# Attention results laid out by tokens and added up by VectorE, with four of eight query products placed inside the result blocks

### What is the reference?

```python
# x: (8, 512, 128) float32; H = 8 heads of 128; 9 experts of width 352, the best 2 of each token
xn = layernorm(x)
q = xn @ Wq + bq + positions          # 8 heads
k = xn @ Wk + bk + positions          # one, shared by the heads
v = xn @ Wv + bv
p_h = softmax(causal(q_h @ k.T / sqrt(128)))
x = x + concat_h(p_h @ v) @ Wo        # = x + sum_h p_h @ (v @ Wo_h)
n = layernorm(x)
x = x + sum_e weight(n, e) * ((silu(n @ Wg_e) * (n @ Wu_e)) @ Wd_e)
```

### What does the change do?

The probabilities stay undivided. A block of results is now made by tokens (the transposed probabilities are the weights, the folded values the moving side), each head for itself; VectorE scales it by the inverse sums and adds it to x, 128 columns at a time. The value bias is made as a row for all partitions and added to x once in a sequence. The copy with the bias on ScalarE, the transposes back and the add of 512 columns are gone. The query product of head s+3 is placed between the third and the fourth block of results in slots 1 to 4; before, slots 1 to 5 began with that of head s+2. Slot 1 still begins with that of head 3.

```diff
-            def attend(b, h, first):
-                pe.wait_ge(act_pT, 32 * b + 4 * h + 3)
...
-                q3 = (QT - 1) * 128
-                for kt in range(QT - 1):
-                    pe.matmul(o_bank[:, kt * 128:q3], vw[:, kt, h * D:(h + 1) * D],
-                              pT[:, h % 2, kt, kt * 128:q3], start=(h == 0 and kt == 0),
-                              stop=False)
-                pe.wait_ge(act_pT, 32 * b + 4 * h + 4)
-                for kt in range(QT):
-                    last = pe.matmul(o_bank[:, q3:], vw[:, kt, h * D:(h + 1) * D],
-                                     pT[:, h % 2, kt, q3:], start=False,
-                                     stop=(h == H - 1 and kt == QT - 1))
-                last.then_inc(pe_av, 1)
+            def attend(b, h, q0, q1):
+                if q0 == 0:
...
+                        pe.wait_ge(dve_acc, 32 * b + 4 * h)
+                for qt in range(q0, q1):
+                    pe.wait_ge(act_pT, 32 * b + 4 * h + qt + 1)
+                    for kt in range(qt + 1):
+                        last = pe.matmul(o_bank[:, qt * D:(qt + 1) * D],
+                                         pT[:, h % 2, kt, qt * 128:(qt + 1) * 128],
+                                         vw[:, kt, h * D:(h + 1) * D], start=(kt == 0), stop=(kt == qt))
+                if q1 == QT:
+                    last.then_inc(pe_av, 1)
...
-                pe.wait_ge(dve_pn, n + 1)
+                pe.wait_ge(act_p, n + 1)
...
             def body(b, first, last, odd):            # TensorE
...
-                    if 0 < s < H - 2:
-                        queries(b, s + 2)
+                    if s == 1:
+                        queries(b, 3)
...
-                        attend(*prev, first or s == 0)
+                        attend(*prev, 0, QT - 1)
+                        if 1 <= s < H - 3:
+                            queries(b, s + 3)
+                        attend(*prev, QT - 1, QT)
...
-                    if not first and s == 1:
-                        residual(b - 1, True)
...
-            def normalise(b, h):
-                def inverse(q0, q1):
-                    dve.wait_ge(act_p, 32 * b + 4 * h + q1)
-                    count["n"] += 1
-                    dve.reciprocal(rinv[:, h % 2, q0:q1], rsum[:, h % 2, q0:q1]).then_inc(dve_step, 1)
...
-                    dve.tensor_scalar(p, p, rinv[:, h % 2, qt:qt + 1], None, ALU.mult).then_inc(dve_pn, 1)
...
+            def inverse(b, h):
+                dve.wait_ge(act_p, 32 * b + 4 * h + 4)
+                dve.reciprocal(rinv[:, h % 2, :], rsum[:, h % 2, :]).then_inc(dve_rinv, 1)
+
+            def value_bias(b):
...
+                dve.tensor_tensor(xb, xb, bvo[:, :].rearrange("p (o d) -> p o d", o=1).broadcast_to((128, QT, D)),
+                                  ALU.add).then_inc(dve_bias, 1)
+
+            def accumulate(b, h):
+                dve.wait_ge(pe_av, 8 * b + h + 1)
...
+                for t in range(QT):
+                    dve.scalar_tensor_tensor(out=x_tile(b, t), in0=o_bank[:, t * D:(t + 1) * D],
+                                             scalar=rinv[:, h % 2, t:t + 1], in1=x_tile(b, t),
+                                             op0=ALU.mult, op1=ALU.add).then_inc(dve_acc, 1)
...
             def body(b, first, last, odd):            # VectorE
                 for s in range(H):
+                    if s > 1:
+                        accumulate(b, s - 2)
+                    elif not first:
+                        accumulate(b - 1, H - 2 + s)
                     for qt in range(QT):
                         masked(b, s, qt)
...
-                    normalise(b, s)
+                    if s > 0:
+                        inverse(b, s - 1)
+                    elif not first:
+                        inverse(b - 1, H - 1)
...
+                    if s == 1:
+                        value_bias(b)
```

More of the change, by code:

```diff
@@ L67 @@
 VW_ORDER = [(0, 0), (1, 0), (0, 1), (1, 1), (2, 0), (2, 1), (3, 1), (3, 0)]
-STEPS = 2 * H + 2 * 2 + 1 + (5 * TOPK + 1) + 4
+STEPS = 2 * 2 + (5 * TOPK + 1) + 4
 C_ID = 0
@@ L134, in block_kernel @@
         wvo_sb = [sb(f"wvo_sb{i}", [128, H * D], F32R) for i in range(2)]
-        bvo = sb("bvo", [128, 1])
+        bvo = sb("bvo", [128, D])
         wr_sb = sb("wr_sb", [128, E])
@@ L175, in block_kernel @@
         xn2T = oT
+        bv_wide = oT[:, 0:D]
         lg = sb("lg", [128, TOPK, QT * E])
@@ L268, in block_kernel @@
         dve_xn = sem("dve_xn"); dve_kT = sem("dve_kT"); dve_vw = sem("dve_vw"); dve_q = sem("dve_q")
-        dve_negs = sem("dve_negs"); dve_pn = sem("dve_pn"); dve_x2n = sem("dve_x2n")
+        dve_negs = sem("dve_negs"); dve_rinv = sem("dve_rinv"); dve_acc = sem("dve_acc"); dve_bias = sem("dve_bias"); dve_bv = sem("dve_bv"); dve_x2n = sem("dve_x2n")
         dve_oh = sem("dve_oh"); dve_gap = sem("dve_gap"); dve_slot = sem("dve_slot"); dve_lg = sem("dve_lg")
@@ L274, in block_kernel @@
         pe_q = sem("pe_q"); pe_s = sem("pe_s"); pe_t = sem("pe_t"); pe_av = sem("pe_av")
-        pe_x2 = sem("pe_x2"); pe_xn2T = sem("pe_xn2T"); pe_lg = sem("pe_lg"); pe_cnt = sem("pe_cnt")
+        pe_xn2T = sem("pe_xn2T"); pe_lg = sem("pe_lg"); pe_cnt = sem("pe_cnt")
         act_xnT = sem("act_xnT"); act_vw = sem("act_vw"); act_p = sem("act_p")
-        act_pT = sem("act_pT"); act_oT = sem("act_oT"); act_xn2T = sem("act_xn2T"); act_e2 = sem("act_e2")
+        act_pT = sem("act_pT"); act_xn2T = sem("act_xn2T"); act_e2 = sem("act_e2")
         xs_out = sem("xs_out"); rows_free = sem("rows_free"); wd_zero = sem("wd_zero")
@@ L590, in transposes, with normed @@
                 last.then_inc(pe_t, 1)
-            def attend(b, h, first):
-                pe.wait_ge(act_pT, 32 * b + 4 * h + 3)
[L594 to L598, removed]
-                        pe.wait_ge(act_bvo, 1)
-                q3 = (QT - 1) * 128
-                for kt in range(QT - 1):
-                    pe.matmul(o_bank[:, kt * 128:q3], vw[:, kt, h * D:(h + 1) * D],
-                              pT[:, h % 2, kt, kt * 128:q3], start=(h == 0 and kt == 0),
-                              stop=False)
-                pe.wait_ge(act_pT, 32 * b + 4 * h + 4)
-                for kt in range(QT):
-                    last = pe.matmul(o_bank[:, q3:], vw[:, kt, h * D:(h + 1) * D],
-                                     pT[:, h % 2, kt, q3:], start=False,
-                                     stop=(h == H - 1 and kt == QT - 1))
-                last.then_inc(pe_av, 1)
-            def residual(b, in_body):
-                pe.wait_ge(act_oT, b + 1)
+            def attend(b, h, q0, q1):
+                if q0 == 0:
+                    if h == 0:
+                        pe.wait_ge(dve_vw, 4 * b + 4)
+                    if isinstance(b, int) and b == 0 and h == 0:
+                        pe.wait_ge(act_bvo, 1)
+                    else:
+                        pe.wait_ge(dve_acc, 32 * b + 4 * h)
[7 more added lines that the diff above has]
+                    last.then_inc(pe_av, 1)
+            def normed(b, in_body):
                 if in_body:
                     pe.wait_ge(dve_vw, 4 * b + 8)
[L619 to L623, removed]
                 pe.wait_ge(dve_x2n, b + 1)
@@ L658, in value_bias @@
                 pe.wait_ge(pool_wsum, 3)
-                pe.matmul(o_bank[:, 0:1], wo_sum[:, 0:D], bkv_sb[:, 1:2],
+                pe.wait_ge(dve_bv, 1)
+                pe.matmul(o_bank[:, 0:D], bv_wide, wo_sum[:, 0:D],
                           start=True, stop=True).then_inc(pe_bvo, 1)
@@ L699, in body @@
                             value_bias()
-                    if not first and s == 1:
-                        residual(b - 1, True)
                     if not first and s == 3:
-                        normed(b - 1)
+                        normed(b - 1, True)
                     if s >= H - 2 and not last:
@@ L791, in expert_group @@
                     if first and i == 1:
-                        pe.wait_ge(act_oT, B)
+                        pe.wait_ge(dve_acc, 4 * H * B)
                     m_product(g, i, e[i], True)
@@ L798, in expert_group @@
                     if isinstance(g, int):
[L799 to L802, removed]
+                        if (g, i) == (0, 4):
+                            normed(B - 1, False)
                         elif (g, i) == (0, 5):
@@ L811, in _ @@
             m_transpose(0, 0)
-            attend(B - 1, H - 1, False)
+            attend(B - 1, H - 1, 0, QT)
             expert_group(0, True, False)
@@ L845, in value_bias @@
                 act.wait_ge(pe_bvo, 1)
[L846 to L850, removed]
+                act.copy(bvo[:, :], o_bank[:, 0:D]).then_inc(act_bvo, 1)
             def queries(b, h):
@@ L911, in body @@
                     if s == 0:
-                        if not first:
-                            output(b - 1)
                         for kt in range(QT):
@@ L974, in _ @@
             m_rows(0, 0)
-            output(B - 1)
```

(40 more changed lines are left out.)

### What did one profiled run look like?

The page is one execution under the profiler, slowest core; times in us unless marked ns, Lnnn a source line. Parts: engine busy times, 40 slices in busy tenths (PEclk is TensorE's granted clock), DMA queues, the critical chain, the costliest instruction groups (busy, mean ns, idle before and its releaser), DMA issues.

```text
span 667.2 us, 14285 instructions
## 1 busy us (share of the span) xinstructions
PE 620.2 (93%) x4107; PEld 549.5 (82%) x4108; DVE 510.6 (77%) x1703; ACT 391.8 (59%) x1127; POOL 262.2 (39%) x246
## 2 busy tenths in 40 slices
PE   8899999999989999998999999999997999999950
PEld 6688788888868888886888888888797999999940
DVE  4788788979868897986889798899688555565626
ACT  3577577757746766765676676676743444444420
POOL 4665331252153116215412621532445644444430
PEclk9899999999989999999999999999999899999995
DMA  9125100000000000000000000001013222122229
GB/s 273 59 66 140 34 1 0 5 30 1 2 26 8 0 0 32 0 0 23 12 0 0 32 0 0 29 5 33 28 46 97 73 63 63 56 63 63 64 71 335
DMA packets 34859, 30.78 MB, mean 46 GB/s; under 512 B 4880, under 2 KB 31216, under 8 KB 34800
## 3 DMA queue, kind: packets, MB, share of 16 engines
q1 hardware_dynamic: 30160, 20.51, 11.1%
q0 software_dynamic: 4352, 8.99, 4.0%
q10 hardware_dynamic: 288, 0.66, 0.3%
HBM read 17.93 MB, written 12.21 MB: 45 GB/s over the span
## 4 chain that ended last, share of the span: by engine, by line
PE 57%; issue 17%; DVE 10%; POOL 7%; DMA 4%; ACT 3%; SPq 2%; POOLq 0%; DVEq 0%
PE bank L506 10%; PE bank L510 9%; PE bank L507 9%; PE bank L774 6%; PE bank L588 6%; PE bank L604 5%; PE bank L609 5%; POOL qT L405 4%; PE bank L763 3%; DVE pr L1072 3%; POOL xs_dram L394 2%; DMA vw<-y_dram 2%; DVE pr L1059 1%; ACT pr L859 1%; PE bank L748 1%
## 5 line engine op out<-in xcount | busy, mean ns | idle before, releaser
L405 POOL TENSOR_TENSOR qT<-qT_in,qT 128x512 fp32r<-128x512 f32 x64 | 85.2, 1331 | 212.9 <-ACT qT L854 211.3
L859 ACT ACTIVATE pr<-pr,nmax 128x128 f32<-128x128 f32 (+3 forms) x256 | 142.4, 559 | 41.2 <-DVE nmax L1059 39.1
L1059 DVE CUSTOM_DVE_ANT_0 pr<-bank,cst 128x128 f32<-128x128 f32 (+3 forms) x256 | 117.2, 489 | 44.3 <-PE bank L510 36.2
L867 ACT COPY pT<-bank 128x128 f32<-128x128 f32 (+3 forms) x256 | 105.5, 423 | 77.2 <-PE bank L588 75.1
L588 PE MATMUL bank<-cst,pr 128*128 128x128 f32 x640 | 103.0, 273 | 0.9 <-ACT pT L867 0.5
L1072 DVE TENSOR_SCALAR pr<-pr,rinv 128x128 f32<-128x128 f32 (+3 forms) x256 | 101.5, 441 | 2.3
L481 POOL DMA_INDIRECT y_dram<-pr,wgu_in x72 | 69.3, 963 | 78.4 <-ACT pr L956 74.9
L604 PE MATMUL bank<-pT,vw 128*128 128x384 f32 (+2 forms) x384 | 94.8, 383 | 0.0
L604 PEld LDWEIGHTS bank<-pT,vw 128*128 128x128 f32 x384 | 71.1, 190 | 24.1
L588 PEld LDWEIGHTS bank<-cst,pr 128*128 128x128 f32 x640 | 78.6, 140 | 14.0 <-issue 3.9
L506 PE MATMUL bank<-kT,qT 128*128 128x256 f32 (+2 forms) x192 | 80.6, 420 | 1.6 <-POOL qT L405 1.1
(11 more groups left out here) (156 smaller groups left out, 1238.0 us busy)
## 6 DMA issues: line engine op xcount, KB each, us to landing
wgu_in<-xs_dram SPq DMA_DIRECT2D x72, 65.0 KB, 1.9
x_all<-L_attn_x SPq DMA_DIRECT2D x8, 256.0 KB, 5.4
pT<-y_dram SPq DMA_DIRECT2D x4, 512.0 KB, 5.2
vw<-y_dram SPq DMA_DIRECT2D x4, 512.0 KB, 8.5
out<-x_all SPq DMA_DIRECT2D x8, 256.0 KB, 6.4
wgu_in<-L_ffn_Wg SPq DMA_DIRECT2D x9, 176.0 KB, 2.3
wgu_in<-L_ffn_Wu SPq DMA_DIRECT2D x9, 176.0 KB, 2.5
wd_sb<-L_ffn_Wd SPq DMA_DIRECT2D x2, 576.0 KB, 6.8
```

The source lines that it names most:

```text
L405: pool.tensor_tensor(qT[1][:, h % 2, :], qT_in[:, h % 2, :], qT[0][:, h % 2, :].bitcast(F32), ALU.subtract).then_inc(pool_ql, 1)
L859: act.activation(p, p, ACT.Exp, bias=nmax[:, h % 2, qt:qt + 1], scale=-1.0, accum_out=rsum[:, h % 2, qt:qt + 1]).then_inc(act_p, 1)
L867: act.copy(pT[:, h % 2, 0:qt + 1, qt * 128:(qt + 1) * 128], t_bank[qt % 2][:, 0:(qt + 1) * 128].rearrange("p (k q) -> p k q", q=128)).then ...
L1059: dve.tensor_tensor_reduce(out=pr[:, h % 2, PR[qt]:PR[qt + 1]], in0=s_bank[qt], in1=cst[:, C_MASK + T - w:C_MASK + T], scale=-SCALE, scala ...
```

### What were the times without the change?

| | before |
|---|---|
| time, median of 3 runs | 668.39 us (667.53 to 668.66) |
| the profiled execution's own time | 669.21 us |
| its span | 667.2 us |
| instructions | 14285 |
| PE busy | 620.2 us (93%) |
| PEld busy | 549.5 us (82%) |
| DVE busy | 510.6 us (77%) |
| ACT busy | 391.8 us (59%) |
| POOL busy | 262.2 us (39%) |
| 180 to 300 us: PE, DVE, ACT busy | 115.95, 99.83, 79.40 us of 120 |

### What was predicted before the run?

TensorE was taken to bound the attention, busy 115.95 of 120 us between 180 and 300 us. The terms -10 - 3.5 - 1 + 11 + 1 + 0.5 summed to -2 us, giving 666.5 us, between 658 and 675.

### Faster or slower?

Slower: a run takes 1.1% more time than it did.

The changed kernel takes 675.08 us (median of 4 runs, 673.66 to 676.35) against 667.96 us before: a ratio of 1.0108, with a 95% interval of 1.0083 to 1.0133. It is 7.1 us slower.

The account below looks back on a forecast made before the run.

Parts of the forecast that it names:

- The results take 20 instructions a head where there were 14, 1 us in all: In TensorE's blocks of results: same 1,280 columns a head, 20 instructions instead of 14, adding 1 us in all.
- The moved product waits 0.45 us, 24 times, 11 us: Slots 1 to 3 of eight sequences: query product waits about 0.45 us for VectorE to empty its bank, adding 11 us.
- The strongest way to slower: Additions heading each slot, after norms, delay VectorE; moved product waits 0.9 us, kernel 677 us; slower by over 0.2%: chance 0.36.
- Some 10 us of waits for transposed probabilities go: Fourth block of results: some 10 us of TensorE's 12.8 us wait for transposed probabilities, blamed on late VectorE, would go.
- The transposes back, 3.5 us: On TensorE: eight groups of transposes back, 0.44 us each from start to start, go, saving 3.5 us in all.
- The division before the last head's transposes, 1 us: Before the last head's transposes: about 1 us of VectorE's division would go.
- +0.5 us for start and setup: At the kernel's start and setup: the change would add 0.5 us.
- the 0.26 that was estimated: VectorE's four additions of 128 columns a head: about 0.26 us each, from its other PSUM reads, some 67 us.

### Why was the prediction wrong?

Two costs of about the same size make the kernel slower, and without either of them it would have been faster than before. **The main cause**, by a little the larger, is the query product's new place: with it put back alone, and the rest of the change kept, the kernel took 662.4 us instead of 675.1; with it moved alone in the kernel before, 677.4 instead of 668.0. In its new place the product waits in slots 1 to 3 (a slot is the stretch of one head) until VectorE has taken out the fourth block of scores and then read the product of the head before: the timeline shows it starting at 270.90 right behind that read, 0.43 us after TensorE was ready. Each of the three slots is 0.54 or 0.55 us longer by it. The second cost is the one that the prediction did not have: TensorE's loop over sequences has grown too long to be kept, and its code is fetched again at each jump back. With TensorE's loop written out alone the changed kernel took 665.1 us instead of 675.1.

The prediction gave 666.5 us from a sum of -2 us. The sum without the moved product was -13 us, and the changed kernel with the product back in front and the loop written out took 654.4 us against 667.9, which is -13.5. With the product in its new place and the loop written out it took 665.1 us against 668.1, which is -3.0 against the forecast -2. So what separates the result from the forecast is the loop's code. That the gains come out right in sum is partly luck, for single terms were off both ways. Term by term:

- *The results take 20 instructions a head where there were 14, 1 us in all.* This is the step that failed. The instructions themselves are cheap: slots 5 and 7, where no new wait shows, grew by 0.04 or 0.05 us, some 3 us if all 64 slots pay it. But an iteration of TensorE's loop grew from 1,436 matmuls and weight loads to 1,612, and its code no longer stays on the engine. Queue q8 brings 16 blocks of 16 KB in a stretch where it had brought none, TensorE idles for "issue" 4.3 and 4.0 us at the two jumps back, and behind them the granted clock was 0.50 for 10.2 us where it had been for 3.4. In the traces the two jumps cost 12.3 us instead of 7.2. With TensorE's loop written out the changed kernel took 10.0 us less; the same edit in the kernel before gave 1.1 us. The prediction looked at an instruction's rate only, not at where the code is kept.
- *The moved product waits 0.45 us, 24 times, 11 us.* Right in mechanism and nearly in size: 12.7 us by putting it back, 10.7 with the loop written out. The strongest way to slower named this same wait, but with twice the length; it did not double in the changed kernel. The result near its 677 us came about in another way.
- *Some 10 us of waits for transposed probabilities go.* Too large. The 12.8 us that the prediction started from are idle time of the weight loads; that of the products themselves was 9.2 us. It did go, but 4.1 us of it was two waits of 2.07 and 2.01 us at the loop's jumps back, where VectorE itself stalls for 3 us. That stall is still there and only reaches TensorE by another way. Away from the jumps, slot 2 fell from 6.24 to 5.82 us and slot 3 from 6.82 to 6.25 us with the query products in front: (0.42 + 0.57) x 6 = 5.9 us.
- *The transposes back, 3.5 us.* Right: with the query products in front slot 1 fell by 0.41 us, about the 0.44 of such a group, for 3.3 us in eight sequences at that rate.
- *The division before the last head's transposes, 1 us.* It did not come. TensorE went from the results of the head before into these transposes without a wait that the profile shows, in both kernels: from the last slot's first scores to the last head's first results it is 6.51 us before (471.21 to 477.72) and 6.43 after (476.69 to 483.12).
- *+0.5 us for start and setup.* Wrong in sign. Slot 0 of the first sequence fell from 15.95 to 12.45 us. Before, TensorE had waited there 1.97 us for the folded value weights, which VectorE made only after its first division, and then ran for 3.4 us at a granted clock of 0.50; after, it did neither. Slots 5 and 6 of the last sequence fell by 1.0 and 1.4 us, which no term had.
- *Not in the sum:* slot 6 grew from 6.82 to 7.30 us, 2.9 us over six sequences. There VectorE comes to the additions late, behind router work of the sequence before, and TensorE now waits for them: its weight loads for the results idled 3.5 us in six waits for the additions and 1.7 us in six more for probabilities. In the timeline the results of one such slot begin 3.59 us after the slot's first scores (295.58 less 291.99), where before it was 3.27 (294.63 less 291.36). This was read from the traces and not tried.

The Trainium skill, page "Runtime: NRT & Kernel Launch", section "Instruction fetch mechanics", says that TensorE keeps 128 KiB of code, 2,048 instructions, refilled in blocks of 16 KiB, and that a taken branch to code outside what is kept waits for a fetch. The blocks (16 of 16 KB in 230 us) and the stalls at the jumps (4.3 and 4.0 us of idle time) agree with the traces. It also speaks of a window of two blocks; by that the kernel before, with 1,543 recorded instructions an iteration (waits and register steps included), would have fetched at its jumps too, and it did not. And the changed loop was fetched again with 1,735, well below 2,048. So in these runs the length that is kept lies between 1,543 and 1,735 instructions; why it is not 2,048, they do not show.

What stays open: why TensorE stalls twice at each jump in the changed kernel, but only once when waits that were over long ago are put into the loop of the kernel before until it is about as long (1,745 recorded instructions). That kernel took 669.6 us, only 1.5 us more than before, so the length alone does not set the price of a jump. Where the loop's start lies in its 16 KB block may decide it, but that wasn't tried. Nor was it tried to keep the loop and shorten its code.

### What carries over to other kernels?

A product that is moved to cover one wait has waits of its own: before it is moved, find the last reader of the bank that it writes, and lay that reader's end beside the new start. Count the instructions of a loop as well as their rate: a change that adds instructions to a long loop can push its code out of what the engine keeps, and then each jump back stalls, and the granted clock can fall behind the stall; idle time for "issue" at the jumps and new packets in an instruction queue show it. And do not book all of a wait as gain: sort out first the part that another engine's stall passes on, since it comes back by another way.

### What did the runs show of the hardware?

- TensorE's loop was fetched again in every iteration once it was too long: about 8 blocks of 16 KB an iteration with 1,735 and with 1,745 recorded instructions, none after the first pass with 1,543. Straight code streams without harm: with the loop written out q8 brought 13 blocks in the same 230 us, and PE idled for "issue" only 1.9 us in the whole run, against 1.8 in the kernel before.
- Stalls of two engines at the same jump overlap. In the kernel before, 202 more instructions in TensorE's loop brought about 3 us of stall (3.0 and 2.9) at each of two jumps and 1.5 us to the kernel, because VectorE's stall of 3.1 us was there already.
- A stall at a jump can cost more than its length. In the changed kernel TensorE idled 8.2 us in the stalls at two jumps, and the granted clock was 0.50 for 10.2 us behind them; in the same kernel with the loop written out TensorE idled 3.4 us there, waiting for VectorE's additions, and the clock stayed full.
- VectorE stalls for 3.0 to 3.2 us at each jump before and after the change, and in the fastest kernel of the study (654.4 us) still for 6.6 us in two jumps. The two jumps took that kernel 6.7 us beyond the same slots elsewhere. VectorE's loop was never written out, so what its stalls cost is not tried.
- The addition of 128 columns from PSUM to x took 343 ns each and 1.13 us for four in a row, 0.28 us apiece, against the 0.26 that was estimated.
